# Draining once per group instead of after every instruction in three loops of a three-part network on eight cores

**Profiler page.** The page is one execution under the profiler, slowest core; times in us unless marked ns, Lnnn a source line. Parts: engine busy times, 40 slices in busy tenths (PEclk is TensorE's granted clock), DMA queues, the critical chain, the costliest instruction groups (busy, mean ns, idle before and its releaser), DMA issues.

```text
span 16061.7 us, 103630 instructions; the slowest of 8 cores (15763.2 to 16061.7 us)
## 1 busy us (share of the span) xinstructions
PE 8207.2 (51%) x33376; PEld 3451.2 (21%) x33376; DVE 4470.6 (28%) x7026; ACT 1861.5 (12%) x2462; POOL 737.2 (5%) x869
## 2 busy tenths in 40 slices
PE   6510110112578989976211111111367857899998
PEld 2100000001223434432000000000123312344443
DVE  1376776775210000001533333333211121100000
ACT  2212221221111000002100000000001011000010
POOL 0000000000000000000000000000000000001000
PEclk8655555556789999888555555555577767799999
DMA  4111001002223454453011111111222422344545
GB/s 87 36 65 41 17 16 34 16 16 73 69 23 42 57 89 55 49 125 80 7 13 14 16 16 15 13 15 14 50 49 23 88 62 21 33 53 75 74 55 119
DMA packets 1132555, 728.42 MB, mean 45 GB/s; under 512 B 952219, under 2 KB 1018395, under 8 KB 1116795
## 3 DMA queue, kind: packets, MB, share of 16 engines
q0 software_dynamic: 961280, 487.06, 20.5%
q1 hardware_dynamic: 170738, 234.73, 6.5%
HBM read 787.98 MB, written 168.80 MB: 60 GB/s over the span
## 4 chain that ended last, share of the span: by engine, by line
DVE 23%; issue 22%; PE 18%; PEld 13%; another core or an unknown queue 9%; ACT 7%; DMA 4%; DVEq 2%; SPq 1%; PEldq 1%; POOL 1%; ACTq 0%; POOLq 0%
DVE ARENA L62 23%; PE PSA L62 10%; PE PSB L62 8%; ACT ARENA L62 7%; PEld PSA L62 6%; PEld PSB L62 6%; DMA ARENA<-xr 2%; DVEq L64 1%; SPq L62 1%; PEldq L126 1%; POOL ARENA L62 1%; DMA ARENA<-f_h2T 1%; DVEq L62 1%; DVEq L57 0%
## 5 line engine op out<-in xcount | busy, mean ns | idle before, releaser
L62 PE MATMUL PSA<-ARENA 128*128 128x512 bf16 (+4 forms) x15760 | 3937.9, 405 | 3116.8 <-DVEq L62 1734.4
L62 PE MATMUL PSB<-ARENA 128*128 128x512 bf16 (+1 forms) x15040 | 3515.8, 390 | 60.0 <-DVEq L62 7.0
L62 PEld LDWEIGHTS PSA<-ARENA 128*128 128x128 bf16 (+2 forms) x15760 | 1658.2, 106 | 5350.3 <-issue 4127.0
L62 PEld LDWEIGHTS PSB<-ARENA 128*128 128x128 bf16 (+1 forms) x15040 | 1527.4, 102 | 1987.6 <-issue 726.7
L62 DVE TENSOR_TENSOR ARENA<-ARENA 128x1024 bf16<-128x1024 bf16 (+7 forms) x2111 | 1529.7, 725 | 739.5 <-ACT ARENA L62 151.8
L62 DVE SCALAR_TENSOR_TENSOR ARENA<-PSA,s,ARENA 128x512 f32<-128x512 f32 x32 | 24.0, 751 | 4177.7 <-PE PSA L62 4177.7
L62 DVE TENSOR_TENSOR_SCAN ARENA<-ARENA 128x16416 bf16<-128x16416 f32 (+2 forms) x34 | 1108.3, 32596 | 215.0 <-ACTq L62 207.3
L62 ACT ACTIVATE ARENA<-ARENA 128x128 f32<-128x128 f32 (+6 forms) x697 | 383.0, 549 | 4946.2 <-DVEq L62 2152.1
L62 PE MATMUL PSA<-ARENA,ident 128*128 128x512 bf16 x512 | 149.1, 462 | 1410.3 <-DVEq L62 1410.3
L62 ACT ACTIVATE ARENA<-ARENA,A 128x1024 f32<-128x1024 bf16 x512 | 588.4, 1149 | 2016.1 <-DVEq L62 1983.0
L62 PE MATMUL PSB<-ARENA,ident 128*128 128x512 bf16 x512 | 147.5, 459 | 1134.1 <-DVEq L62 1134.1
(11 more groups left out here) (88 smaller groups left out, 2656.6 us busy)
## 6 DMA issues: line engine op xcount, KB each, us to landing
ARENA<-xr POOLq DMA_DIRECT2D x88, 1024.0 KB, 5.5
ARENA<-f_h1T POOLq DMA_DIRECT2D x64, 1024.0 KB, 15.0
sp_h<-ARENA SPq DMA_DIRECT2D x128, 512.0 KB, 10.9
ARENA<-sp_h POOLq DMA_DIRECT2D x128, 512.0 KB, 22.1
ARENA<-f_h2T POOLq DMA_DIRECT2D x64, 1024.0 KB, 14.7
ARENA<-sp_es SPq DMA_DIRECT2D x16, 2048.0 KB
xr<-ARENA SPq DMA_DIRECT2D x96, 256.0 KB, 2.4
sp_zs<-ARENA SPq DMA_DIRECT2D x32, 512.0 KB, 3.6
```

The lines of the kernel that those rows point to most:

```text
L62: inst = Inst(getattr(self.real, name)(*a, **k))
```

**Starting point.**

- three runs: 15896.87, 16204.62 and 16641.32 us (median 16204.62)
- profiled execution, time: 16063.24 us
- its span on the slowest core: 16061.7 us (all cores: 15763.2 to 16061.7)
- TensorE matmuls busy: 8207.2 us (51%)
- VectorE busy: 4470.6 us (28%)
- ScalarE busy: 1861.5 us (12%)
- mean granted TensorE clock, dies 0 and 1: 0.715 and 0.706 of full speed
- chain that ended last: VectorE 23%, issue 22%, matmuls 18%, weight loads 13%, ScalarE 7%

**Reference program.**

```python
# first state-space block, 2048 channels x 16 states
dA = exp(A * dt)                       # per channel, state and time step
u  = (1 - lam) * dt * dA * Bx_prev + lam * dt * Bx
h  = dA * h + u                        # scan over 2048 time steps
y  = sum(h * C, states) + x_path * D
y  = (y * silu(z)) @ W_out.T

# feed-forward block, hidden size 4096, weights in {-1, 0, 1} with a scale per row
h = silu((x @ w1.T) * s1) * ((x @ w2.T) * s2)
h = gelu((h @ h1.T) * s3)
h = gelu((h @ h2.T) * s4)
return (h @ w3.T) * s5
```

**Patch.** In three loops the automatic drain is switched off, and one drain follows the group: the Gelu evictions (groups of 4), the products with B and with C (groups of 16 on VectorE), and the exponentials (groups of 16 on ScalarE). The instructions themselves, their operands and the signals to other engines stay as they were.

```diff
@@ emit_ffn, the Gelu evictions
+            s.auto_drain = False
             for c in range(4):
                 ins = s.act(OT[:, sl * L + c * 512: sl * L + (c + 1) * 512],
                             pset[:, c * 512:(c + 1) * 512], AF.Gelu, scale=C[snm][:, m:m + 1])
+            s.auto_drain = True
+            s.op("drain")
             ins.then_inc(S, 1)
@@ emit_module, the scan stage
+            v.auto_drain = False
             for j in range(16):
                 v.tt(A2[:, j, 1:1025], SL["kxs3"][:, sl * 1024:(sl + 1) * 1024],
                      BRT[:, j * 1024:(j + 1) * 1024], op=ALU.mult)
+            v.auto_drain = True
             v.op("drain").then_inc(V, 1)
...
+            s.auto_drain = False
             for j in range(16):
                 s.act(A1[:, j, 1:1025], SL["dts3"][:, sl * 1024:(sl + 1) * 1024],
                       AF.Exp, scale=C["A"][:, et * 16 + j: et * 16 + j + 1])
+            s.auto_drain = True
             s.op("drain").then_inc(S, 1)
...
+            v.auto_drain = False
             for j in range(16):
                 v.tt(GC[:, j * 1024:(j + 1) * 1024], A2[:, j, 1:1025],
                      CRT[:, j * 1024:(j + 1) * 1024], op=ALU.mult)
+            v.auto_drain = True
             v.op("drain").then_inc(V, 1)
```

**Forecast.** The prediction took each of 32 scan passes as one serial chain, not a throughput limit; 63 us of gaps plus 77 us of overlap, 140 us, came off the base to give 15930 us, between 15740 and 16200.

**Effect.** The edit saved 1.8% of the run time.

| | before | after |
|---|---|---|
| median time, 26 runs each | 16199.48 us | 16007.7 us |
| lowest and highest | 15859.26 and 16715.27 us | 15608.28 and 16571.44 us |
| time ratio after / before, 95% interval | | 0.9817 (0.9737 to 0.9897) |
| profiled execution: span of the slowest core | 16061.7 us | 15606.7 us |
| first scan to 32nd scan, mean of 8 cores | 2539.6 us | 2382.0 us |

The kernel became faster, by 1.0% to 2.6% by the interval of the ratio.

The account below looks back on a forecast made before the run.

Parts of the forecast that it names:

- The forecast's base: Starting time of the whole kernel, said to be taken between the profiled run and the lowest run, less the sum.
- the sum of 140: Scan stage: about 63 us from removed gaps plus about 77 us from overlap, 140 us at most likely, 63 at least.
- on the path: Scan pass: exponentials and products with C lie on its serial chain; products with B are hidden behind the exponentials.
- a visible gap: Scan stage: 65 ns behind each exponential, 67 ns behind each product; removing them over 32 passes gives about 63 us.
- an estimated overlap: Scan stage: fill and emptying overlap the next instruction, 100 ns per exponential and 50 ns per product, about 77 us.
- Gaps alone: Scan stage: only the gaps between exponentials and between products go, about 63 us, the least gain forecast.
- The forecast of about nothing: Gelu evictions, 687 ns each, run beside the matmuls; three drains fewer per tile give about nothing.
- The way to the other side: Products and exponentials slow each other, 32 x 2 us, and TensorE's clock falls in feed-forward; about 16300 us; slower by over 2%: 0.03.

Follow-up runs that it names:

- the scan part alone: Against the kernel before: products with B, products with C and exponentials without drains between them, Gelu evictions as before; ratio 0.9872, first to 32nd scan 2386.0 us.

**Why the prediction was right, and which term of it was too small.**

**The main cause.** The gain comes from the scan stage. Each of its 32 passes is one serial chain (exponentials, scan, products with C, matmuls, evictions), and the change took 5.1 us out of every pass (80.1 to 75.0 us): about 160 us of some 16,100 us, or 1.0%. With the exponentials' drains removed alone, the time from the first scan to the 32nd fell from 2539.6 to 2460.3 us; with those of the products with C alone, to 2464.0 us; both gains together are 154.9 us of the 157.6 us that the whole change took there.

**The time and the chances.** The forecast was 15930 us, between 15740 and 16200, with 0.87 for a change within 2%. The median is 16007.7 us and the ratio 0.9817, so both hold. The ratio's interval (0.9737 to 0.9897) reaches beyond 2% at one end and excludes "no difference" at the other. The time alone says little for the mechanism: the range would have held, by half a microsecond, with no gain at all (16199.48 us before). The forecast's base was about 16070 us (15930 plus the sum of 140), just above the profiled run of 16063.24 us and not between it and the lowest run, as its text has it; it was some 130 us under the median of the 26 runs before, and the sum of 140 us was smaller than the 192 us between the two medians. These two errors partly cancel, and that is luck. What bears the forecast out is the scan stage, where about 140 us were forecast and 157.6 us measured.

**What lies on the path.** The prediction took the exponentials and the products with C to be on the path and the products with B to be hidden behind the exponentials. That held. In the kernel after, the products with B take 9.73 us beside exponentials of 16.74 us, and the scan still waits 7.07 us for ScalarE; with only the exponentials shortened and the products with B still at 12.26 us, VectorE still waited 4.51 us.

**The sum.** The prediction counted a visible gap of 65 ns for each exponential and 67 ns for each product, and on top an estimated overlap of 100 and 50 ns, 140 us in all. Measured start to start, exponentials came closer by 179 ns (165 forecast) and products by 164 ns (117 forecast). Of this the gaps were near the forecast, 69 and 71 ns, since 16 instructions have 15 gaps between them and the prediction divided by 16. The step that was too small is the overlap of the products: it was set at half of the exponentials', and is nearly as large. From the rows: a product is now (9.73 - 0.688) / 15 = 603 ns behind the one before it and takes 688 ns, an overlap of 85 ns; an exponential is (16.74 - 1.135) / 15 = 1040 ns behind the last and takes 1135 ns, an overlap of 95 ns. No row that the forecast had showed the 100 or the 50 ns; the runs showed 95 and 85 ns. Gaps alone, the forecast's lower bound of 63 us, would have missed more than half of it.

**Why removing a drain gives more than the gap that it shows.** With drains, the record of the next exponential began 69 ns after the one ahead had ended; without them it begins 95 ns before that. The gap shows the first part only. From start to start an exponential lost 178 ns by these rows: 69 ns of gap, 95 ns of overlap, and 14 ns by which its record was longer. For a product it is 71, 85 and 7 ns, together 163 ns. A second drain behind each instruction lengthened a pass by 1.8 us only, against the 5.1 us that removing the first drains saved: so a drain as an instruction (41 to 48 ns each) is the smaller part of the cost, and the overlap that it forbids is about half.

The Trainium skill, page "ScalarE: Activation LUTs", section "What ACT_TABLE_LOAD costs", says that back-to-back activations overlap by about 93 ns. The 95 ns of this trace agree. The Trainium skill's page "VectorE: DVE Perf Modes", section "The DRAIN you can't avoid", says that the pipeline flush behind a VectorE instruction can't be skipped by chaining instructions without semaphores, and also that a next instruction that is not held starts earlier. In this trace neighbouring products overlap by 85 ns as soon as the explicit drain between them is gone. That agrees with the second of these; the first is no reason to keep a drain that the program itself issues.

**The Gelu evictions.** The forecast of about nothing held. Four evictions take 2.42 instead of 2.96 us beside 27.79 us of matmuls, and the matmuls into PSB were idle for 60.0 us before and 60.1 us after. With the Gelu part alone the scan stage took 2539.2 us and a Gelu phase at a clock of 0.98 the same 921 us, as before the change.

**The way to the other side** was that exponentials and products, both without gaps, slow each other, and that the clock falls further in the feed-forward stages. Neither showed in the two profiled executions: an exponential took 1135 ns after and 1149 ns before, and the mean clock of the dies was 0.724 and 0.728 after, 0.715 and 0.706 before.

**What stays open.** The ratio of 0.9817 means about 294 us of the 16063 us of the profiled run before, and the scan stage gives about 160 us of them; that is just outside the interval, whose near end (0.9897) stands for 165 us. The medians of the 26 runs each are 192 us apart. The profiled executions show where such a surplus can lie: in the stages behind the scan, at another granted clock. One Gelu phase took 1028.7 us at 0.89 before and 956.1 us at 0.96 after. The clock also fell with the Gelu part alone (1097.10 us at 0.83) and with the scan part alone (1065.20 us at 0.86), so neither part holds it up. The scan part alone measured 0.9872 (0.973 to 1.0014) and the Gelu part alone 0.993 (0.9832 to 1.0027); both agree with 1% from the scan and nothing from the Gelu evictions, but neither excludes 1.00, and their product is 0.980, so the whole times alone don't tell how the gain divides. Times at the same clock speak for the scan stage: a straight line through the time of each core against its granted clock puts the cores after (30 executions) about 145 us below those before (24 executions, taken with the experiments). That is a rough estimate, 116 or 177 us when the two sets of executions before (13 and 11) are taken apart, and the shorter scan stage moves the mean clock a little by itself. The mean clock was 0.707 in the former and 0.712 in the latter, so nothing there shows that the change keeps the clock up. That the rest is chance in the clock is the likeliest reading and not shown.

**What to carry to other kernels.**

When a profile shows a gap behind every instruction of a row of independent ones, look for a drain or a wait that the program itself put there, and count more than the gap: here each drain cost 164 to 179 ns, of which about 70 ns showed. Count only those on the chain that ends last: 512 exponentials and 512 products with C gave 160 us, 512 products with B behind the exponentials and 512 Gelu evictions beside matmuls gave nothing that could be told from the spread. Where whole times scatter by per cents, compare the stage that was changed, core by core: 157.6 us stood out clearly there, where the cores differ among each other by 5.5 us before and 7.5 us after.

**What the runs showed that was not expected.**

- Records of one engine overlap: neighbouring exponentials by 95 ns and neighbouring products by 85 ns, and the busy time of the group is then smaller than count times mean (502.1 us for 480 x 1135 ns).
- A second drain behind a drained instruction costs 41 ns on ScalarE and 48 ns on VectorE, about a quarter of the first.
- TensorE's granted clock in a feed-forward block's second Gelu phase lay between 0.97 and 0.80 from core to core and execution to execution. A phase of 4096 matmuls of the same shape took 948.50 us at 0.97 and 1097.10 us at 0.83; one such drop nearly hides the gain of this change.
- Such drops came to two neighbouring cores together (0 and 1, 2 and 3, and so on), in all 22 cases in the seven traces in which the clock of a Gelu phase was under 0.94. In the first feed-forward block before the change, the second Gelu phase took 1003.4 and 1006.5 us on cores 0 and 1, 955.5 and 956.5 us on cores 2 and 3, 1028.2 and 1028.7 us on cores 4 and 5, and 1119.0 and 1118.1 us on cores 6 and 7.
